# A fourth key-stack slot, self-attention output copies on ScalarE, and later keys and values of the last batch in a fused decoder layer

**Trace summary.** The page is one execution under the profiler, slowest core; times in us unless marked ns, Lnnn a source line. Parts: engine busy times, 40 slices in busy tenths (PEclk is TensorE's granted clock), DMA queues, the critical chain, the costliest instruction groups (busy, mean ns, idle before and its releaser), DMA issues.

```text
span 428.0 us, 9995 instructions
## 1 busy us (share of the span) xinstructions
PE 386.3 (90%) x3950; PEld 265.0 (62%) x3950; DVE 188.9 (44%) x538; ACT 269.1 (63%) x341; POOL 94.8 (22%) x214
## 2 busy tenths in 40 slices
PE   5798697978998999899999999999899999989993
PEld 2686575645564444466667766657676666667792
DVE  2777677538787001031223324222232412257776
ACT  3774455646777779677777777877677787612220
POOL 8939526611221003000000303000030120012300
PEclk9999899989999999999999999999999999999998
DMA  7211853675565989554525534152323000000000
GB/s 245 98 59 59 108 119 97 87 173 157 170 109 114 110 159 109 141 107 99 82 40 72 79 51 62 28 78 45 54 40 62 2 14 2 2 0 2 12 2 12
DMA packets 22711, 32.76 MB, mean 77 GB/s; under 512 B 2712, under 2 KB 15960, under 8 KB 22616
## 3 DMA queue, kind: packets, MB, share of 16 engines
q1 hardware_dynamic: 22256, 31.91, 39.5%
q10 hardware_dynamic: 408, 0.20, 0.3%
HBM read 23.58 MB, written 5.44 MB: 68 GB/s over the span
## 4 chain that ended last, share of the span: by engine, by line
PE 69%; DVE 9%; issue 8%; ACT 7%; DMA 4%; SPq 1%; ACTq 1%; DVEq 0%
PE ps L696 21%; PE ps L681 18%; PE ps L725 12%; PE ps L736 6%; ACT probs L946 5%; DMA kst<-key_parts 3%; PE ps L575 3%; PE ps L523 2%; PE ps L479 1%; PE ps L515 1%; PE ps L587 1%; DVE mid L1288 1%; DMA xsT<-in_xT 1%; ACT mid L912 1%; SPq L368 1%
## 5 line engine op out<-in xcount | busy, mean ns | idle before, releaser
L946 ACT ACTIVATE probs<-ps 128x1024 f32<-128x1024 f32 (+1 forms) x208 | 201.5, 1024 | 76.0 <-PE ps L681 75.5
L681 PE MATMUL ps<-qst,kst 96*128 96x256 bf16 (+1 forms) x832 | 112.5, 274 | 8.1 <-ACT probs L946 5.1
L696 PE MATMUL ps<-probs,vst 128*9 128x256 f32 (+1 forms) x1664 | 105.0, 383 | 2.9 <-issue 2.7
L681 PEld LDWEIGHTS ps<-qst,kst 96*128 96x128 bf16 (+1 forms) x832 | 75.1, 99 | 50.3 <-ACT probs L946 26.4
L725 PE MATMUL ps<-xsT,late 128*128 128x256 f32 x288 | 73.2, 384 | 4.0 <-DVE mid L1288 2.7
L696 PEld LDWEIGHTS ps<-probs,vst 128*9 128x9 f32 (+1 forms) x1664 | 39.3, 91 | 48.3 <-issue 19.4
L315 POOL TENSOR_TENSOR root<-rstd 128x2 f32<-128x2 f32 x30 | 6.2, 207 | 246.3 <-DVE rstd L1153 237.7
L1288 DVE SCALAR_TENSOR_TENSOR mid<-mid,ps 128x512 f32<-128x512 f32 x36 | 24.8, 688 | 79.4 <-ACT mid L912 79.4
L725 PEld LDWEIGHTS ps<-xsT,late 128*128 128x128 f32 x288 | 50.0, 190 | 12.6 <-DVE mid L1288 3.6
L912 ACT ACTIVATE mid<-ps 128x512 f32<-128x512 f32 x36 | 21.6, 600 | 30.9 <-PE ps L725 30.9
L736 PE MATMUL ps<-late,mid 128*128 128x128 f32 x288 | 39.2, 277 | 1.4 <-DVE mid L1294 1.0
(11 more groups left out here) (155 smaller groups left out, 312.5 us busy)
## 6 DMA issues: line engine op xcount, KB each, us to landing
kst<-key_parts SPq DMA_DIRECT2D x144, 100.1 KB
key_parts<-late SPq DMA_DIRECT2D x12, 300.0 KB, 4.0
late<-in_w_moe SPq DMA_DIRECT2D x9, 384.0 KB, 15.7
late<-in_ctxT SPq DMA_DIRECT2D x4, 800.5 KB, 12.3
qst<-qparts SPq DMA_DIRECT2D x33, 64.0 KB
key_parts<-late SPq DMA_DIRECT2D x4, 300.8 KB, 4.4
kst<-kst SPq DMA_DIRECT2D x2, 300.4 KB
xsT<-in_xT SPq DMA_DIRECT2D x1, 512.0 KB, 3.7
```

The lines of the kernel that those rows point to most:

```text
L681: last = pe.matmul(ps[0:LK[k], 2 * (m % 2) + j // 2, (j % 2) * S:(j % 2 + 1) * S], kst[0:ROWS, s, j, 128 * k:128 * k + LK[k]], qst[0:ROWS, ...
L696: last = pe.matmul(ps[32 * j:32 * j + VW, O_BANK, 0:S], vst[0:LK[k], b, k, HG * g + j, :], probs[0:LK[k], m % NP, j * S:(j + 1) * S], star ...
L946: sc.activation(probs[0:LK[k], m % NP, :], ps[0:LK[k], 2 * (m % 2):2 * (m % 2) + 2, :].rearrange("p b n -> p (b n)"), ACT.Exp, scale=SCALE ...
```

**Starting point.**

- time, median of 3 runs: 431.76 us (428.41 to 435.62)
- the profiled execution's own time: 429.95 us
- its span in the trace: 428.0 us
- busy: TensorE matmul, ScalarE, VectorE, GpSimd: 386.3, 269.1, 188.9, 94.8 us
- the exponential L946: 208 times, 1024 ns each, first at 71.8 us, last at 371.5 us
- chain of waits, shares of the span: TensorE 69%, VectorE 9%, issue 8%, ScalarE 7%, DMA 4%
- first expert matmul: 178.89 us

**Reference program.**

```python
# B, S, D = 4, 256, 128; 16 heads of 8; context (4, 1601, 128); all float32
x = layernorm(x + self_attn(x, ...))            # softmax inside chunks of 128, plus softmax over chunk means
x = layernorm(x + cross_attn(x, ctx, ctx, ...)) # 256 queries against 1601 keys, per batch and head
x = layernorm(x + ffn(x, ...))

def cross_attn(query, key, value, ...):
    q, k, v = query @ Wq + bq, key @ Wk + bk, value @ Wv + bv     # split into 16 heads of 8
    attn = softmax(einsum('bhqd,bhkd->bhqk', q, k) / sqrt(8))
    return einsum('bhqk,bhkd->bhqd', attn, v) @ Wo + bo

def ffn(x, ...):                                # h = x @ w1; swiglu = h * sigmoid(h) * (x @ w2) @ w3
    w = softmax over the two largest of x @ gate_w, zero elsewhere
    return sum over 8 experts of swiglu_e(x) * w_e + shared swiglu(x)
```

**Change tried.** A fourth slot is added to `kst`, outside the memory of the self part, and head group 1 goes into it: its load is issued right after the first queries and shifts are stacked, without the wait for the self scores. GpSimd sets that slot's constant rows. The eight copies of the self-attention output out of PSUM go from VectorE to ScalarE. The last batch's `keys` and `values` (n = 12 to 15) move from steps 23 to 36 to steps 34 to 55, every six steps instead of 3.5. The judgement on whether exact shifts are needed is split: batches 1 and 2 at step 31, batch 3 at step 60. Expert weights load in another order (shared, 4 to 7, then 0 to 3), five of them before group 7 and four after the third judgement. The paired steps end at 72 instead of 76.

```diff
-PAIRED = (44, 76)
+PAIRED = (44, 72)
-SLOTS = 3
+SLOTS = 4
+SLOT_OF = (0, 3, 1, 2)
-EXPERTS = (SHARED,) + tuple(range(E))
+EXPERTS = (SHARED,) + tuple(range(4, E)) + tuple(range(4))
...
         if n > 6:
-            add((7 * n - 37) // 2, "keys", n)
-        add((7 * n - 33) // 2, "values", n)
+            add((7 * n - 37) // 2 if n < 12 else 34 + 6 * (n - 12), "keys", n)
+        add((7 * n - 33) // 2 if n < 12 else 37 + 6 * (n - 12), "values", n)
...
-        add(9 + 9 * b, "bound", b)
-    add(40, "gap", 1)
-    add(43, "exact2", 1)
+        add((18, 27, 57)[b - 1], "bound", b)
+    add(31, "gap", 1)
+    add(33, "exact2", 1)
+    add(60, "gap", 2)
+    add(63, "exact2", 2)
...
-        judged_batches = ((0,), tuple(range(1, B)))
+        judged_batches = ((0,), (1, 2), (3,))
...
             def load_group(q):
                 b, g = divmod(q, G)
-                s = q % SLOTS
-                if 0 < q < SLOTS:
+                s = SLOT_OF[q % SLOTS]
+                if 2 <= q < SLOTS:
                     sp.wait_ge(s1_scored, U)
...
             stack_shifts(0)
+            load_group(1)
             store_keys(4)
             store_keys(5)
             exact_keys(0)
             sp.wait_ge(shift_split, 1)
             copy_ones(1)
-            load_group(1)
+            load_group(2)
             store_keys(6)
             copy_ones(2)
-            load_group(2)
+            load_group(3)
             store_keys(7)
             load_ctx(3)
             store_keys(8)
-            load_group(3)
+            store_keys(9)
             stack_queries(1)
             stack_shifts(1)
-            for n in range(9, 13):
-                store_keys(n)
             load_group(4)
+            store_keys(10)
+            store_keys(11)
+            load_group(5)
+            exact_keys(1)
+            store_keys(12)
+            load_group(6)
             for n in range(13, 16):
                 store_keys(n)
-            load_group(5)
-            exact_keys(1)
             until_filled(sp, ("keys", 4 * B - 1), ("values", 4 * B - 1))
...
             for q in range(6, U):
                 if q < 8:
-                    for i in range((0, 3)[q - 6], (3, E + 1)[q - 6]):
+                    for i in range((0, 5)[q - 6], (5, E + 1)[q - 6]):
                         sp.dma_start(moe_w[:, EXPERTS[i], :], w_moe[EXPERTS[i]]).then_inc(moe_loaded[i // 3], 16)
...
-                load_group(q)
+                if q == 6:
+                    exact_keys(2)
+                    sp.wait_ge(shift_split, 3)
+                else:
+                    load_group(q)
...
+            def copy_self_o(w):                      # on ScalarE, after the exponentials of tick w + 1
+                b, gg = divmod(w, 2)
+                sc.wait_ge(s1_av, 2 * w + 2)
+                if gg == 0 and before("turn_o", 1, b):
+                    until_filled(sc, (*before("turn_o", 1, b), 1))
+                sc.activation(osb[:, b % 2, 2 * gg:2 * gg + 2, :], ps[:, O_BANK, :].rearrange("p (g n) -> p g n", g=2), ACT.Copy).then_inc(o_copied, 1)
...
-            def copy_self_o(w):                      # on VectorE, ahead of the jobs of tick w + 1
-                ve.tensor_copy(osb[:, b % 2, 2 * gg:2 * gg + 2, :], ps[:, O_BANK, :].rearrange("p (g n) -> p g n", g=2)).then_inc(o_copied, 1)
...
+                if w == 6:
+                    po.memset(kst_w[0:EXTRA, 3 * SLOT_W:4 * SLOT_W], MINUS_ONES).then_inc(k_rows, 1)
+                    po.wait_ge(k_rows, 2)
```

More of the change, by code:

```diff
@@ L190, in temps @@
             return [base[:, i * S:(i + 1) * S] for i in range(4)]
-        judged_batches = ((0,), tuple(range(1, B)))
-        exact_shift = ((pflat[0:H, 6 * N:6 * N + S], pflat[0:H, 6 * N + S:6 * N + 2 * S]), (mid[0:H, 0:3 * S], mid[0:H, N:N + 3 * S]))
+        judged_batches = ((0,), (1, 2), (3,))
+        exact_shift = ((pflat[0:H, 6 * N:6 * N + S], pflat[0:H, 6 * N + S:6 * N + 2 * S]), (late[0:H, 0:2 * S], late[0:H, 2 * S:4 * S]), (late[0:H, 0:S], late[0:H, S:2 * S]))
         def max2(c):
-            base = (pflat, late)[c]
+            base = (pflat, late, late)[c]
             return (base[:, 0:2402].bitcast(BF16)[:, 0:PARTS * L].rearrange("p (i n) -> p i n", i=PARTS),
@@ L230, in build @@
         gap = sb("gap", [128, 8])
-        wide = sb("wide", [1, 3], I32)
+        wide = sb("wide", [1, 4], I32)
         rinv = sb("rinv", [128, CHUNKS, H])
@@ L252, in build @@
         shifts_redone = [sem(f"shifts_redone{c}") for c in range(2)]
+        ctx_restored = sem("ctx3_restored")
         o2_copied = sem("o2_copied")
@@ L276, in build @@
         max2_loaded, max2_q_ready, max2_scored, max2_taken, max2_turned = (
-            [sem(f"{n}{c}") for c in range(2)] for n in ("max2_loaded", "max2_q_ready", "max2_scored", "max2_taken", "max2_turned"))
+            [sem(f"{n}{c}") for c in range(3)] for n in ("max2_loaded", "max2_q_ready", "max2_scored", "max2_taken", "max2_turned"))
         scored, exp_done, av_done = sem("scored"), sem("exp_done"), sem("av_done")
@@ L391, in stack_shifts @@
                 if b >= 2:
-                    sp.wait_ge(shift_split, 2)
+                    sp.wait_ge(shift_split, b)
                 sp.wait_ge(q_rows, 1)
@@ L404, in exact_keys @@
                     if c:
-                        until_filled(sp, ("keys", 4 * B - 1), ("values", 4 * B - 1))
+                        until_filled(sp, ("keys", 8 + 4 * c - 1), ("values", 8 + 4 * c - 1))
+                    if c == 1:
+                        sp.wait_ge(ctx_loaded[1], 16 * 2)
                     for i, b in enumerate(judged_batches[c]):
@@ L413, in exact_keys @@
                     sp.wait_ge(max2_taken[c], 2 * H * len(judged_batches[c]) + 6)
[L414 to L417, removed]
+                    if c < 2:
+                        sp.wait_ge(q_stacked[c], 16 * (PARTS * PARTS + PARTS))
+                        for i in range(PARTS):
+                            sp.dma_start(qst[i:i + 1, c, :, :], shp[:, i, batch(c)]).then_inc(shifts_redone[c], 16)
+                        sp.wait_ge(shifts_redone[c], 16 * PARTS)
+                    if c == 1:
+                        sp.dma_start(ctxs[:, 1, :], ctxT[3]).then_inc(ctx_restored, 16)
+                        sp.wait_ge(ctx_restored, 16)
             def copy_ones(s):
@@ L660, in exact_maxima2 @@
                     pe.wait_ge(max2_taken[c], tiles * H + 2)
-                    pe.wait_ge(shifts_redone[c], 16 * PARTS)
+                    if c < 2:
+                        pe.wait_ge(shifts_redone[c], 16 * PARTS)
+                    if c == 1:
+                        pe.wait_ge(ctx_restored, 16)
             issued = [0]
@@ L668, in cross_scores @@
                 b, g = divmod(q, G)
-                s = q % SLOTS
+                s = SLOT_OF[q % SLOTS]
                 if k == 0:
-                    pe.wait_ge(kst_ready[s], 16 * PARTS * PARTS * (q // SLOTS + 1) + (16 if s else 0))
+                    pe.wait_ge(kst_ready[s], 16 * PARTS * PARTS * (q // SLOTS + 1) + (16 if s in (1, 2) else 0))
                 if k == 0 and g == 0:
                     pe.wait_ge(q_stacked[b % 2], 16 * (PARTS * PARTS + PARTS) * (b // 2 + 1))
-                if m == 0:
-                    pe.wait_ge(k_rows, 1)
+                if k == 0 and q < 2:
+                    pe.wait_ge(k_rows, q + 1)
                 if m < 2:
@@ L908, in tanh_out @@
                 if k == 0:
-                    sc.wait_ge(shift_split, 2)
+                    sc.wait_ge(shift_split, 3)
                 if k >= 2:
@@ L934, in _ @@
                     self_exp(2 * w + 1)
+                if w:
+                    copy_self_o(w - 1)
                 for name, *which in SELF_JOBS[w]:
@@ L1116, in inter_ratios @@
                 ve.tensor_tensor(si[:, :, :, :], si[:, :, :, :], sm[:, :, :].unsqueeze(2).broadcast_to([128, B, 2, H]), ALU.mult).then_inc(inter_ratio, 1)
-            def copy_self_o(w):
[L1119 to L1122, removed]
-                ve.tensor_copy(osb[:, b % 2, 2 * gg:2 * gg + 2, :], ps[:, O_BANK, :].rearrange("p (g n) -> p g n", g=2)).then_inc(o_copied, 1)
             def turn_o_out(x, b):
@@ L1204, in bound_out @@
                 until_copied(ve, ("bound", b))
-                if b == 0:
-                    ve.tensor_reduce(gap[0:H, 2:3], temps(b)[2][0:H, :], AX.X, ALU.max).then_inc(gap2_max, 1)
-                else:
-                    w = done(ve.tensor_reduce(gap[0:H, 3 + b:4 + b], temps(b)[2][0:H, :], AX.X, ALU.max))
-                if b == B - 1:
+                if b in (0, 3):
+                    ve.tensor_reduce(gap[0:H, (2, 4)[b // 3]:(3, 5)[b // 3]], temps(b)[2][0:H, :], AX.X, ALU.max).then_inc(gap2_max, 1)
+                else:
+                    w = done(ve.tensor_reduce(gap[0:H, 4 + b:5 + b], temps(b)[2][0:H, :], AX.X, ALU.max))
+                if b == 2:
                     ve.wait_ge(dve, w)
-                    ve.tensor_reduce(gap[0:H, 3:4], gap[0:H, 4:7], AX.X, ALU.max).then_inc(gap2_max, 1)
```

(6 more changed lines are left out.)

**Effect.** Faster: a run takes 1.4% less time than it did.

The changed kernel takes 422.51 us (median of 4 runs, 421.79 to 425.1) against 430.09 us before on the same chip (428.4 to 435.62); the ratio is 0.9856, with a 95% interval from 0.9808 to 0.9905. That is 1.4% faster, within 2%. The ratio compares fast runs alone, which leaves out the slowest of the four before (435.62 us), and makes 6.2 us of the change where the medians make 7.6. The profiled executions took 422.40 and 429.95 us.

The account below looks back on a forecast made before the run. TensorE, busy 79.3 of 87 us from 91 to 178 us, was taken as the floor. Gains of 4.1 + 5 + 0.5 - 0.5, about 9 us, off 431.76 gave 422.7 us, 8 in 10 between 416.0 and 430.0.

Parts of the forecast that it names:

- faster by over 2%: Whole kernel: the outcome given chance 0.50, against 0.45 for within 2% and 0.05 for slower.
- loading head group 1's key stack early: Between 87 and 91 us and the 19 us behind: 2.4 us idle and about 1.7 us clock return, 4.1 in all.
- the later keys and values of the last batch: From 91 to 178 us: moved to where VectorE is nearly idle, about 5 of TensorE's 7.7 us idle come back.
- moving the self output copies from VectorE to ScalarE: Self part: one 0.69 us copy leaves VectorE's chain, ScalarE takes on as much before key copies; about 0.5 us gained.
- 1.7 us of low clock: In the 19 us behind 91 us: granted clock 0.91, about 1.7 us (0.09 x 19) to come back.
- a third judgement: The added judgement with its branch: gives about 0.5 us back.
- Nothing of the gain was lost behind step 84: After 178 us, TensorE-held with experts at unchanged steps: time gained before step 72 should reach the end whole.
- The prediction's way to slower: At step 72: expert weights issued after step 55 instead of 36 come late, TensorE stands, about 435 us; slower 0.05.

**Why the prediction's time was right and its steps were not.**

The prediction's 422.7 us is within 0.2 us of the measured median of 422.51 us, but by luck twice over. It took 9 us off a median of 431.76 us; with one more run the time before is 430.09 us, and the gain was 7.6 us by the medians and 6.2 by the ratio, so "faster by over 2%", which it held the likeliest, didn't come. And the terms were wrong in both directions. It gave 4.1 us to loading head group 1's key stack early, 5 us to the later keys and values of the last batch, and 0.5 us to moving the self output copies from VectorE to ScalarE. Measured by undoing each in the changed kernel, they are worth 0.4, 2.1 and 3.5 us; each of these holds only with the other parts in place.

**The main cause is the move of the copies.** With them put back on VectorE, the changed kernel took 426.01 us; with them alone moved, the kernel before took 425.51 us, against 430.87. The prediction had seen one copy of 0.69 us on the chain of waits and priced its duration. What cost time was its place. In VectorE's program that copy stands ahead of the first layer norm, and it waited for 32 score and 32 value matmuls of the self part, while the norm's input had been ready since 41.50 us. VectorE in the kernel before (its idle time, and what ended it, in brackets):

```profile
41.08 0.42 DVE L1172 TENSOR_TENSOR xs<-ps,xs 128x256 f32<-128x256 f32 x1
44.09 0.69 DVE L1123 COPY osb<-ps 128x512 f32<-128x512 f32 x1 [2.58 <-PE ps L587]
44.69 0.47 DVE L1142 BATCH_NORM_STATS2 stats<-xs 128x6 f32<-128x128 f32 x2
```

Chain of waits of the kernel before, 28 to 145 us:

```profile
41.04 1.99 PE ps L575 x32
43.03 1.04 PE ps L587 x32
...
44.09 0.69 DVE osb L1123
44.78 0.40 DVE stats L1142 x2
...
49.16 0.44 PE ps L623 x2
49.60 3.07 PE ps L575 x32
52.67 1.50 PE ps L587 x32
```

and of the changed kernel:

```profile
41.23 0.44 DVE xs L1194
41.69 0.50 DVE stats L1164 x2
...
47.72 0.44 PE ps L640 x2
48.16 1.99 PE ps L592 x32
50.14 0.99 PE ps L604 x32
```

The norm starts 3.1 us sooner and runs beside the matmuls instead of behind them. It ends 1.44 us sooner, and the two groups of 32 matmuls behind it take 2.98 us instead of 4.57, as the clock isn't at its lower level there. Some of that is lost later; from the first self exponential to the first cross exponential 2.6 us stay. In the four traced kernels with the copies on ScalarE this stretch took between 50.06 and 50.34 us; in those with the copies on VectorE 52.87 us before and 53.9 us in two with the fourth slot, and 56.02 us in one whose traced execution had the low clock for longer. The clock goes with it: in the one traced execution of each kernel, between the clock's rise near 10 us and step 72, each of the four kernels with the copies on VectorE ran at the lower level in two stretches, each of the four with the copies on ScalarE in one. Of the 3.5 us about 1 isn't this wait: with the copies back on VectorE the last of them came 1.03 us later, behind the memset of the fourth slot, which the kernel before doesn't have.

**The early load was aimed at a real wait, but the low clock hid most of its worth.** The prediction counted 2.4 us of TensorE's idle time and 1.7 us of low clock behind it as gained by loading head group 1, whose first step is step 13, early. The wait of the kernel before is there, and in the changed kernel it's gone. But with the load put back behind the self part the changed kernel took 422.91 us. The load is then issued at 69.21 us instead of 71.71, and the cross-attention that uses it starts as much sooner; what hides the wait is the granted clock at half (1.2 of 2.4 GHz) from 74.1 to 77.5 us, by which steps 0 to 12 take 17.89 us instead of 16.04, and a transfer that lands 16.6 us after its issue instead of 18.4. With the copies alone moved, where the clock stays up in these steps, a wait of 1.1 us at step 13 is left (2.05 us from step 12 to 13 instead of 0.92). Alone, with the copies on VectorE and the last keys and values early, the early load took 428.46 us, a ratio of 1.0009 to the kernel before. It takes 4.19 us off steps 12 and 13, as forecast, but step 5 gets 1.63 us longer under the low clock, so 2.56 stay up to step 16; 1.04 of them go on a longer self part, held up by the memset of the fourth slot's constant rows, and 0.97 on steps 16 to 60, where the judgements have moved. The one traced execution of that kernel is still 2.4 us shorter than that of the kernel before, from steps 60 to 84; the timed runs, ten of it and twenty-six of the kernel before, show no difference.

**The 1.7 us of clock came back at 91 us and were lost again at 75.** The prediction read the low clock from 91 us as a cost of the wait for group 1. It went from there, but the changed kernel has the same loss at 75 us (32 value matmuls in 2.95 us instead of 1.84), just behind the self part, with TensorE busy 4.09 of 6 us from 66 to 72 and 1.89 of 3 us from 72 to 75. With the last keys and values early again the clock did not fall there, and steps 0 to 16 took 23.41 us instead of 24.96; it fell earlier instead (0.84 on average from 41 to 52 us), and the self part was no longer for it, 50.34 us. The same is seen with the copies alone moved. So where it falls differs between kernels that run the same work up to there, and what decides that isn't settled by these runs.

**The later keys and values were right in direction, two to three times too large.** The prediction took TensorE's idle time from 91 to 178 us (7.7 us) and expected 5 back. Undone, the move is worth 2.1 us by the medians, with intervals that overlap, and 1.6 by the traces from step 16 to 60: 3.36 us saved between steps 16 and 40, 1.76 given back between steps 40 and 60, where the matmuls now stand and TensorE is busy 19.43 of 20 us (125 to 145 us). About half of what the move saves is paid where the matmuls now stand.

**The smaller terms.** The prediction took 0.5 us off for a third judgement. With the last keys and values at their old steps, steps 16 to 60 got 0.97 us longer when the judgements moved (63.27 us instead of 62.30); the third itself stands at step 60, behind this stretch, and wasn't measured apart. Steps 60 to 84 took 30.7 us in every kernel with the new schedule, 32.00 us with the copies alone moved and 32.90 us before; which edit of the schedule does this (the paired steps that end at 72, the order of the loads) was not tried apart. These 1.3 us or more outweigh the 0.97. Nothing of the gain was lost behind step 84: steps 84 to 207 took 177.09 us in both kernels, as the prediction held. The prediction's way to slower, expert weights that come too late for step 72, did not occur: they landed in 5.1 us (median) instead of 15.7, and the first expert matmul ran at 172.54 us instead of 178.89.

**What to carry to other kernels.**

A wait in an engine's program costs all that stands ready behind it; price a short operation by what it holds back, not by its own duration. When several parts of a change act on the same stretch, price each with the others in place, and look at what lies ahead of the use as well as of the issue: here a load that had come too late was on time in part because the steps before its use ran at the lower clock. A sum can match by opposite errors, so undo each part before its price is used again.

**What the runs showed of the hardware.**

A GpSimd memset (24 x 3204 float32, 2.76 us) held up some VectorE operations that read and wrote SBUF alone: a 128x2 `tensor_scalar` took 1.29 us instead of 0.17, and with the memset elsewhere a 128x256 cast took 2.70 us instead of 0.29; each ended with the memset, within 0.15 us. Not all were held: the `bn_stats` pair and the `bn_aggr` pair just ahead of the `tensor_scalar`, during the same memset, took 0.49 and 0.25 us as in the kernel before. The Trainium skill, page "SBUF — State Buffer", section "Who interferes with whom", says that VectorE in a mode that uses both port pairs contends with GpSimd, and that the one that comes second waits for the other's whole instruction; both victims here agree with that, with 1.29 and 2.70 us, though no trace here shows the mode in which they ran.

The first layer norm of the changed kernel shows a milder form. It now runs beside GpSimd's masking of keys (eight operations, 4.33 us from 41.02 us). Chain of waits of the changed kernel:

```profile
43.79 0.50 DVE root L319
44.31 0.52 DVE root L321
```

and of the kernel before, where the same operations come after GpSimd has finished:

```profile
46.74 0.17 DVE root L315
46.94 0.17 DVE root L317
```

Operations of 0.17 us take up to 0.52. So of the 3.1 us by which the norm starts sooner only 1.44 reach its end. That GpSimd's work is the cause is read from the overlap in time; no run moved the masking away.
